# Expert layers of a four-block tower: second row pair turned behind the first product, two weight loads held, resident weights loaded during the inverse

**Profile.** The page is one execution under the profiler, slowest core; times in us unless marked ns, Lnnn a source line. Parts: engine busy times, 40 slices in busy tenths (PEclk is TensorE's granted clock), DMA queues, the critical chain, the costliest instruction groups (busy, mean ns, idle before and its releaser), DMA issues. The chain is left out here.

```text
span 1264.6 us, 21987 instructions
## 1 busy us (share of the span) xinstructions
PE 1034.8 (82%) x8683; PEld 814.6 (64%) x8683; DVE 523.3 (41%) x1276; ACT 370.3 (29%) x854; POOL 286.4 (23%) x324
## 2 busy tenths in 40 slices
PE   7788888798998999846998489649994899639993
PEld 7566475554657889736997254539992455529993
DVE  0483774454145367541221561532225154541222
ACT  0434534223333422213433221212221244403320
POOL 1100695311002000223542000034422000133431
PEclk9888988799997799857999599659996989659997
DMA  9500000000000000095752591035542500134552
GB/s 367 160 1 1 0 1 1 3 1 1 1 0 2 3 3 4 2 227 163 237 170 83 118 203 29 25 101 172 162 136 70 112 1 1 49 101 126 173 158 95
DMA packets 44357, 103.17 MB, mean 82 GB/s; under 512 B 6624, under 2 KB 25120, under 8 KB 44128
## 3 DMA queue, kind: packets, MB, share of 16 engines
q1 hardware_dynamic: 31408, 77.59, 21.5%
q0 software_dynamic: 7248, 16.03, 4.8%
q10 hardware_dynamic: 5600, 8.15, 2.3%
HBM read 90.25 MB, written 11.50 MB: 80 GB/s over the span
## 5 line engine op out<-in xcount | busy, mean ns | idle before, releaser
L2132 PE MATMUL psum<-moe_w,moe_hidden 128*128 128x192 f32 x552 | 99.4, 331 | 0.0
L248 PE MATMUL psum<-ident,normed 128*96 128x128 f32 (+1 forms) x168 | 34.9, 337 | 78.1 <-DVE normed L239 64.6
L2132 PEld LDWEIGHTS psum<-moe_w,moe_hidden 128*128 128x128 f32 x552 | 88.6, 190 | 2.9
L248 PEld LDWEIGHTS psum<-ident,normed 128*96 128x96 f32 (+1 forms) x168 | 20.8, 154 | 90.5 <-DVE normed L239 49.4
L2079 POOL DMA_INDIRECT returned_rows<-moe_rows,moe_goes_to x46 | 46.7, 1015 | 133.0 <-DVE moe_rows L2204 69.0
L2117 PE MATMUL psum<-moe_rowsT,moe_w 128*128 128x128 f32 x552 | 71.4, 280 | 0.0
L2117 PEld LDWEIGHTS psum<-moe_rowsT,moe_w 128*128 128x128 f32 x552 | 69.6, 197 | 0.3
L2175 ACT ACTIVATE moe_hidden<-psum,moe_w 128x128 f32<-128x128 f32 x138 | 38.1, 375 | 59.8 <-PE psum L2122 59.8
L1748 POOL DMA_INDIRECT moe_rows<-token_rows,moe_source x46 | 45.7, 993 | 32.4 <-issue 25.0
L2132 PE MATMUL psum<-switch_w,switch_hidden 128*128 128x192 f32 x276 | 49.7, 331 | 0.0
L2189 DVE COPY moe_w<-experts_w 128x1158 f32 (+1 forms) x46 | 35.0, 762 | 27.4 <-issue 16.8
(11 more groups left out here) (487 smaller groups left out, 2346.1 us busy)
## 6 DMA issues: line engine op xcount, KB each, us to landing
moe_w<-moe_w_dram SPq DMA_DIRECT2D x46, 576.0 KB, 3.9
switch_w<-switch_w_dram SPq DMA_DIRECT2D x23, 576.0 KB, 3.9
experts_w<-moe_w_dram SPq DMA_DIRECT2D x2, 2304.0 KB, 15.1
experts_w<-switch_w_dram SPq DMA_DIRECT2D x1, 4608.0 KB, 25.5
experts_w<-switch_w_dram SPq DMA_DIRECT2D x3, 1536.0 KB, 38.3
patches<-patches_dram ACTq DMA_DIRECT2D x8, 512.0 KB, 12.3
patches<-patches_dram SPq DMA_DIRECT2D x8, 512.0 KB, 18.9
moe_outs<-returned_rows SPq DMA_DIRECT2D x16, 192.0 KB, 3.7
```

Source lines behind the costliest of these rows:

```text
L248: last = pe.transpose(jobs.bank(key)[0:n, i * P:(i + 1) * P], self.XN[:, 2 * q + i, lo:lo + n], self.c.ident[:, :])
L2132: last = pe.matmul(c.bank[2 * u][:, 0:D], hid[b % 2][:, m, :], r2[b % RING2][:, m, :], start=(m == 0), stop=(m == FT - 1))
```

**Old kernel.**

| what | before |
|---|---|
| median of three runs | 1263.88 us (1263.51 to 1264.08) |
| the profiled execution: its own time, its span | 1266.35 us, 1264.6 us |
| TensorE matmul busy | 1034.8 us, 82% of the span |
| VectorE, ScalarE, GpSimd busy | 523.3, 370.3, 286.4 us |
| second product's weights of the top-2 layers: 46 loads of 576 KB, median to landing | 3.9 us (3.4 to 7.3) |
| resident weights of the first expert layer on ScalarE's queue: 3 loads, 768 KB, median to landing | 24.1 us |
| bias rows `moe_b` of the first expert layer: one load, 768 KB, to landing | 22.6 us |

**Reference program.**

```python
V = jnp.swapaxes(K, -1, -2) / denom
for _ in range(n_iter):
    KV = K @ V
    V = 0.25 * V @ (13.0 * I - KV @ (15.0 * I - KV @ (7.0 * I - KV)))
...
padded = jnp.zeros((E, cap, D), x.dtype).at[se, pos].set(xf[pt])
hidden = jax.nn.gelu(jnp.einsum('ecd,edh->ech', padded, w1) + b1[:, None, :], approximate=False)
out = jnp.einsum('ech,ehd->ecd', hidden, w2) + b2[:, None, :]
expert_out = out[se, pos] * pw[:, None]
final = jnp.zeros((T, D), x.dtype).at[pt].add(expert_out)
```

**Patch.** The resident weights of the first expert layer get their place before the inverse and are loaded by the sync engine's queue while the inverse runs; only the bias rows `moe1_b2` are still loaded in the routing stage. In all three block stages the second pair of rows is turned behind the first product of block 0, on TensorE and on ScalarE; the loads of the second product's weights of blocks 2 and 3 wait for that first product; and ScalarE loads its function's table at the stage's start.

```diff
@@ nystrom_attention
-        nystrom_invert(c)
+        c.wres = c.ctx.enter_context(c.nc.sbuf_tensor("experts_w1", [P, SE, WROW], F32, side="right"))
+        c.wres_in, c.wres_at = c.ctx.enter_context(c.nc.semaphore("experts_w1_in")), 0
+        nystrom_invert(c, lambda sp: load_experts(c, sp, "moe1", 8, b1=True))
@@ nystrom_invert
-def nystrom_invert(c):
+def nystrom_invert(c, load):
         with stage(nc, JOB_SEMS + "eyes_ready rest_ready") as (block, s):
+            block.sync(load)
@@ route_top2
             def _(sp):
                 write_rows(c, sp, 0, c.XN)
                 if load:
-                    load[0](sp)
+                    load(sp)
             def _(act):
                 write_rows(c, act, 1, c.XN)
-                if load:
-                    load[1](act)
@@ experts_in_blocks, sync engine
                     e = sp.value_load(expert_of(b), min_val=0, max_val=E - 1)
+                    if 2 <= b < RING2:
+                        sp.wait_ge(s["hidden_ready"], 1)
                     if b >= RING2:
                         sp.wait_ge(s["outputs_ready"], b - RING2 + 1)
                     sp.dma_start(r2[b % RING2][:, :, :], w2[e]).then_inc(s[f"w2_in{b % RING2}"], 16)
@@ experts_in_blocks, tensor engine
                 turn(0)
-                turn(1)
                 for b in range(BLOCKS):
                     hidden(b)
+                    if b == 0:
+                        turn(1)
                     if b % 2 and (b + 3) // 2 < len(GROUPS):
                         turn((b + 3) // 2)
                     if b:
                         outputs(b - 1)
@@ experts_in_blocks, scalar engine
+                load_table(c, func)
                 if affine is not None:
                     act.wait_ge(c.wres_in, wres_done)
                 take_rows(0)
-                take_rows(1)
                 for b in range(BLOCKS):
                     ...
                         last.then_inc(s["hidden_taken"], 1)
+                    if b == 0:
+                        take_rows(1)
@@ later_layers
-    c.wres = c.sb("experts_w1", [P, SE, WROW])
-    c.wres_in, c.wres_at = c.ctx.enter_context(c.nc.semaphore("experts_w1_in")), 0
-    c.wres_at += 16 * 6
+    c.wres_at += 16
     def load_moe1(sp):
-        sp.dma_start(W[0:HF, 0:8, 0:FF], by_expert(w1[:, :, 0, :])).then_inc(c.wres_in, 16)
         sp.dma_start(moe1_b2.rearrange("p e d -> p (e d)"), c.w["moe1_b2"].rearrange("(o e) d -> o (e d)", o=1).broadcast_to([P, 8 * D])).then_inc(c.wres_in, 16)
-
-    def load_moe1_rest(act):
-        act.dma_start(W[HF:P, 0:8, 0:FF], by_expert(w1[:, 0:P - HF, 1, :])).then_inc(c.wres_in, 16)
...
-    top2_ffn(c, "moe1", c.tile["moe1_gate"], ACT.Gelu, 1e-9, norm, True, load_experts_in_route=(load_moe1, load_moe1_rest), load_next=TTT_LATE + LATE, b2=moe1_b2)
+    top2_ffn(c, "moe1", c.tile["moe1_gate"], ACT.Gelu, 1e-9, norm, True, load_experts_in_route=load_moe1, load_next=TTT_LATE + LATE, b2=moe1_b2)
```

More of the change, by code:

```diff
@@ L2936, in later_layers @@
     moe1_b2 = c.sb("moe1_b2", [P, 8, D], ttt_mem)
-    c.wres_at += 16 * 6
-    w1, W = c.w["moe1_w1"], c.wres
-    by_expert = lambda m: m.rearrange("e p f -> p e f")
+    c.wres_at += 16
     def load_moe1(sp):
-        sp.dma_start(W[0:HF, 0:8, 0:FF], by_expert(w1[:, :, 0, :])).then_inc(c.wres_in, 16)
         sp.dma_start(moe1_b2.rearrange("p e d -> p (e d)"), c.w["moe1_b2"].rearrange("(o e) d -> o (e d)", o=1).broadcast_to([P, 8 * D])).then_inc(c.wres_in, 16)
-    def load_moe1_rest(act):
-        act.dma_start(W[HF:P, 0:8, 0:FF], by_expert(w1[:, 0:P - HF, 1, :])).then_inc(c.wres_in, 16)
[L2948 to L2951, removed]
     def norm(returned):
         norm_and_turn(c, c.H, c.XN, c.XT, D, c.eps5, returned=returned)
-    top2_ffn(c, "moe1", c.tile["moe1_gate"], ACT.Gelu, 1e-9, norm, True, load_experts_in_route=(load_moe1, load_moe1_rest), load_next=TTT_LATE + LATE, b2=moe1_b2)
+    top2_ffn(c, "moe1", c.tile["moe1_gate"], ACT.Gelu, 1e-9, norm, True, load_experts_in_route=load_moe1, load_next=TTT_LATE + LATE, b2=moe1_b2)
     test_time_training(c, load_switch)
```

**Outcome.** New time over old: 0.9933, so faster.

The changed kernel takes 1256.12 us (median of 6 runs, 1252.17 to 1257.06), the kernel before 1263.98 us beside it. The ratio is 0.9933, with a 95% interval of 0.9914 to 0.9951: faster, but by 8 us and not by 20.

The account below looks back on a forecast made before the run. TensorE's waits for gathered rows at the block stages' heads were taken to reach the end of the kernel. Gains of 4.5 + 16 = 20.5 us gave 1243.4 us; predicted 1243.5 us, 8 times in 10 between 1238 and 1251.

Parts of the forecast that it names:

- two gains: 4.5 us from moving the loads out of the first expert layer's routing, 16 us from the new order at three heads.
- that traffic: Resident weights that only the first expert layer loads while routing; its first turn waits 9.86 us, the others 5.45 and 5.15.
- a way to end slower: Block stages: held loads collide with following pairs' gathers, TensorE's clock falls; some 8 us each, about 1267 us; slower: 0.02.
- The second term: Heads of three block stages: block 0's product runs under the wait for pair 1's gathers; three times 5.3 us make 16.

**Why the prediction was wrong: the load cost the inverse 9 us.**

The forecast was 1243.5 us, from two gains that add up to 20.5 us; measured were 1256.12 us in the place of 1263.98, ratio 0.9933 (0.9914 to 0.9951).

The main cause is the load in its new place. 4.6 MB of weights, issued at once at the start of the inverse (the burst), kept the DMA engines full for some 21 us, and the inverse took 78.53 us in the place of 69.45. TensorE stood still three times (the gaps), for 3.51, 2.68 and 0.79 us, in the middle of groups of products (a product is one matmul instruction) and with no semaphore to wait for, and then ran 3.4 us at the lower level of its clock (granted 0.85 over 11.2 us). In the first 23 us of the inverse the queue that carries instructions moved 5 packets of 16 KB before and 2 after. With the new order alone and the load left in the routing stage, the inverse took 69.46 us and the kernel 1248.92 us (0.9872); with the same bytes in the inverse but one expert at a time, 69.46 us and 1246.58 us (0.9847); with the load at once, but one stage later, 69.45 us and 1246.87 us (0.9853). With only the small pieces taken out of the burst, the inverse still took 77.77 us.

Point by point:

- "With that traffic moved into the inverse, which moves hardly any data, I expect about 4.5 us": this is the step that failed, and by its second half. The routing did get shorter, from 30.62 to 26.12 us, by the 4.50 us that were named. But that the inverse moves hardly any data was taken as reason enough to give the load no cost there. The inverse moves little (3 GB/s), but that little is its instructions: one 16 KB packet about every 5 us, for 1824 short products. A term of +9.1 us was missing. The sum 20.6 - 9.1 = 11.5 us is what the spans of the two profiled executions differ by (11.6); the medians differ by 7.9, since the profiled execution before lay 2.4 us above its median and the one after 1.2 us below.
- The forecast named a way to end slower, loads and gathers colliding so that TensorE waits block after block. That did not come: from the end of the head (the time from the first turn to the first weight load of a second product) to the last second product each block stage took 100.75 to 100.79 us before and after. No cost was looked for in the stage that received the load.
- The second term, block 0's first product under the wait for the second pair of rows, had the right mechanism: 16 us were forecast, 16.06 us came in the profile (4.21, 5.16 and 6.69) and 15.8 us with the new order alone. In the switch layer block 1 was to start near 842 to 843.5 us where it had started at 848.45, that is 8.5 to 10 us behind the first turn; in the three layers it started 9.83, 9.16 and 8.34 us behind it. That the sum came out to the tenth is partly luck: single heads gained 4.2 to 6.7 us by the clock that TensorE had there, and the sum was 14.5 to 14.7 us in the other three runs with the new order.
- That no later wait eats the gain at the heads was right: with the new order alone the whole span fell by 15.9 us, from 1264.6 to 1248.7 us.
- With the burst's cost removed, the kernel gains 18.7 to 19.0 us (1265.54 to 1246.87 and 1246.58 us), near the 20.5 us of the forecast. Against the new order alone (1248.92 us) that is only 2.1 to 2.3 us, with overlapping intervals, and not the 4.5 us by which the routing got shorter. In the profiles the head of the first layer took 11.98 us with the load left in the routing stage and 13.2 to 14.9 us in the four runs with it elsewhere; whether the load's place or chance makes that difference, one profile of each does not show.

What is shown and what is argued: that the burst and its pace decide, and in which stage it falls, is shown by the runs. That it is the rate of products that makes the inverse different is read from three stages (1824 products in 69 us paid; 192 in 22 us, and in the kernel before 139 in 44 us beside a burst of the same 200 GB/s, did not) and was not varied by itself. That the gaps are a want of instructions is shown by where they stand and when they end: exactly 256 instructions apart, where 70 packets bring 17962 instructions, 257 each; each ends 2.9 to 3.1 us behind the start of a packet; the first packet came 8.7 us into the inverse in the place of 3.1, when TensorE had already stood for 0.6 us; and there is no other releaser. Whether such a packet waits behind the load's packets in its DMA engine or elsewhere on its way stays open; the packet's own transfer is little longer (1.3 to 1.6 us for the three that end a gap, 0.9 to 1.4 us in the kernel before).

The Trainium skill, page "Runtime: NRT & Kernel Launch", section "Instruction fetch mechanics", says that a sequencer fetches its instructions in blocks of 16 KiB over a DMA queue of its own while it executes. The packets of 16 KB on the queue called "instruction", one for 257 of TensorE's instructions, agree. It also says that crossing a block's end is mostly hidden. By these runs that holds for the inverse with no load or a paced one, and not beside the burst, where 7.0 us of waiting came into the open.

**What to carry to other kernels.**

A stage with idle DMA engines is not yet a free place for a bulk load: look at its "instruction" queue and at the rate of its instructions. The inverse, a stage of many short matmuls, paid 9 us for a load at once. Putting the load beside a stage of few products, or cutting it into pieces with pauses, brought the inverse back to 69.45 us here. When a transfer is moved, price the stage that receives it as well as the one that loses it.

**What the runs showed of the hardware.**

- A load of 4.6 MB at about 200 GB/s beside 64x64 matmuls of 0.03 us each made gaps of up to 3.5 us in TensorE that no semaphore releases, 256 instructions apart; 2 packets came on the "instruction" queue in 23 us in the place of 5. The same load beside a stage with 192 products in 22 us made none.
- Over the whole kernel that queue moved 70 packets of 16 KB for TensorE's 17962 recorded instructions (8683 products, as many weight loads, the rest semaphore instructions and drains): one for 257.
- Paced to about 70 GB/s on the mean, the same 4.6 MB cost the same matmuls nothing (69.46 us after 69.45).
- The head of a block stage varies between runs of the same order by the granted clock: with the new order it took 11.1 to 14.9 us. From the second turn to its end it took 3.6 us where TensorE's clock had already risen when that turn began (granted 1.00, a turn's weight load 0.14 us), and 6.3 to 6.4 us where it had not and stayed low nearly to the end (granted 0.53 to 0.54, 0.18 to 0.23 us).
